# A graph-attention layer: low halves of x on VectorE, another order of loads, a tail by blocks and pairs

## The diff under test

- The low halves of x are all made on DVE: blocks 0 and 1 of a chunk before its second word, 2 and 3 after it. POOL only has the roots left.
- The next chunk's context and x are issued between a chunk's two pieces and no longer behind them. The last piece is loaded as two halves with a semaphore each, and the masks of the last chunk are made block by block.
- PE multiplies the first two blocks of the last chunk for groups 0 to 5 as they come, and the rest group by group. Before, all four blocks of the last chunk were multiplied group by group, and for the last group two more.
- Reciprocal, residual sum, root and shift handle groups 0 and 1, 2 and 3, 4 and 5 together, and 6 and 7 alone. The last group's division is on ACT.
- The bound reductions stand ahead of the last normalising on DVE, the rest of the flag's computation behind it.
- Weight vectors and biases come in one load. Seven warm-up matmuls at the start are left out; eight stand before and eight behind the first row products, as before.

```diff
-    LAG = 2
-    WARM = 7
+    TAIL = 6
+    BATCHES = ((0, 1), (2, 3), (4, 5), (6,), (7,))
...
+                if a == NP - 1:
+                    for s in range(PB):
+                        sp.dma_start(ring[:, a % NAB, s, :], adj[a][:, s, :]).then_inc(s_adjl[s], 16)
+                    return
...
             for c in range(1, NCH):
-                for a in range(c * PPC, (c + 1) * PPC):
-                    load_piece(a)
+                load_piece(c * PPC)
                 if c + 1 < NCH:
                     load_context(c + 1)
                     load_x(c + 1)
+                load_piece(c * PPC + 1)
...
-                    nc.gpsimd.tensor_tensor(xs[:, n % 2, :, :], rows, factors, ALU.mult).then_inc(s_xs, 1)
-                    n += 1
-                    pool.wait_ge(s_xs, n)
-                    nc.gpsimd.tensor_tensor(X16[:, c % NXH, s:s + 2, 1, 0:D], xs[:, (n - 1) % 2, :, :],
-                                            X16[:, c % NXH, s:s + 2, 0, 0:D], ALU.subtract).then_inc(s_plo, 1)
...
-            pe.wait_ge(s_warm, 1)
-            warm_up(WARM)
...
-                block(jb, range(G if jb < JB - CB - LAG else G - 1)).then_inc(s_mm, 1)
-
+                block(jb, range(G)).then_inc(s_mm, 1)
+            for jb in range(JB - CB, JB - PB):
+                x_high_ready(jb)
+                pe.wait_ge(s_word, jb + 1)
+                block(jb, range(TAIL))
             for g in range(G):
-                for jb in range(JB - CB - (LAG if g == G - 1 else 0), JB):
+                for jb in range(JB - PB if g < TAIL else JB - CB, JB):
...
             for c in range(1, NCH):
                 pack(c)
                 words(c * CB)
-                low(c)
+                low(c, (0, 1))
                 words(c * CB + 1)
+                low(c, (2, 3))
                 if c + 1 < NCH:
                     right_dots(c + 1)
                     clip(c + 1)
                 words(c * CB + 2)
                 words(c * CB + 3)
...
+            def reciprocal(turn, k):
+                g, e = BATCHES[k][0], BATCHES[k][-1] + 1
+                dve.wait_ge(s_grp, turn * G + e)
+                nc.vector.reciprocal(st[:, g:e, 0], ps[:, g:e, D]).then_inc(s_rd, 1)
...
+                moments(turn, 4, unscale)
+                shift(turn, 3)
+                if turn == 0:
+                    bounds_by_row()
+                dve.wait_ge(s_rstd, turn * NB + NB)
                 nc.vector.tensor_scalar(y[:, G - 1, :], y[:, G - 1, :], st[:, G - 1, 7:8], st[:, G - 1, 10:11],
                                         ALU.subtract, ALU.mult).then_inc(s_last, 1)
+                if turn == 0:
+                    bounds()
```

More of the change, by code:

```diff
@@ L20, with build @@
 EPS = 1e-5
-def build(nc, x, adj, ctx_in, w_common, w_vectors, b_both, out):
+def build(nc, x, adj, ctx_in, w_common, w_small, out):
     NCH, _, _, D = x.shape
@@ L50, in build @@
     OWN = G // CB
-    LOW = [0 if c < OWN else CB // 2 for c in range(NCH)]
-    low_done = [sum(LOW[:c]) for c in range(NCH + 1)]
-    pool_done = [sum((CB - n) // 2 for n in LOW[:c]) for c in range(NCH + 1)]
     XL = D + 8
@@ L59, in build @@
     NXH = 4
-    LAG = 2
-    WARM = 7
     FILL = 8
+    TAIL = 6
+    BATCHES = ((0, 1), (2, 3), (4, 5), (6,), (7,))
+    NB = len(BATCHES)
+    BATCH_OF = {g: k for k, batch in enumerate(BATCHES) for g in batch}
     BANK = 512
@@ L92, in build @@
         W = sb("w_common_rows", [P, HB, CIN])
-        wcol = sb("weight_vectors", [P, 2, HB])
+        wsmall = sb("weight_vectors_and_biases", [P, 2 * HB + 2])
         wrep = sb("weight_vectors_repeated", [P, 2, HB, P])
@@ L106, in build @@
         fit = sb("x_within_bounds", [P, 2 * NCH])
-        xs = sb("x_scaled", [P, 2, 2, D])
         warm = sb("warm_up", [P, BANK], F16)
@@ L113, in build @@
         Ea = sb("row_exponentials", [P, 3, G])
-        bias = sb("biases", [P, 2])
         bsum = sb("bias_sum", [P, 1])
@@ L127, in build @@
         gx = sb("general_x_scale", [P, 8])
-        power, zero = small[:, 0:1], small[:, 1:2]
+        wcol = wsmall[:, 0:2 * HB].rearrange("p (v h) -> p v h", v=2)
+        bias = wsmall[:, 2 * HB:2 * HB + 2]
+        power, zero = small[:, 4:6], small[:, 1:2]
         ps = stack.enter_context(nc.psum_tensor("accumulators", [P, G, BANK], F32))
@@ L144, in build @@
         s_w = sem("weights_in")
-        s_wc = sem("weight_vectors_in")
-        s_b = sem("biases_in")
+        s_wc = sem("weight_vectors_and_biases_in")
         s_ctx = [sem(f"context_in{k}") for k in range(NCB)]
@@ L174, in build @@
         s_keep = sem("masks_ready")
+        s_keepl = sem("last_masks_ready")
+        s_adjl = [sem(f"last_adjacency_in{k}") for k in range(PB)]
         s_half = sem("first_words_of_first_groups_ready")
@@ L179, in build @@
         s_lo = sem("x_low_ready")
-        s_xs = sem("x_scaled_by_pool")
-        s_plo = sem("x_low_ready_by_pool")
         s_sq = sem("x_squares_summed")
@@ L185, in build @@
         s_rd = sem("reciprocal_ready")
-        s_quo = sem("quotient_ready")
-        s_lquo = sem("last_quotient_ready")
+        s_quo = sem("quotients_ready")
         s_res = sem("residual_ready")
@@ L239, in load_x @@
                 if c >= OWN + NXB:
-                    sp.wait_ge(s_lo, low_done[c - NXB + 1])
-                    sp.wait_ge(s_plo, pool_done[c - NXB + 1])
+                    sp.wait_ge(s_lo, CB * (c - NXB + 1))
                     sp.wait_ge(s_sq, 2 * (c - NXB + 1))
@@ L256, in store @@
                 sp.dma_start(out[n % G], y[:, n % G, :]).then_inc(s_store, 16)
-            sp.dma_start(wcol[:, :, :], w_vectors.rearrange("v (p h) -> p v h", p=P)).then_inc(s_wc, 16)
+            sp.dma_start(wsmall[:, :], w_small[:, :]).then_inc(s_wc, 16)
             sp.dma_start(W[:, :, :], w_common.rearrange("(p h) k -> p h k", p=P)).then_inc(s_w, 16)
             load_context(0)
-            sp.dma_start(bias[:, :], b_both.broadcast_to([P, 2])).then_inc(s_b, 16)
             load_x(0)
@@ L313, in _, with roots @@
                                     pattern=[[-1, P]], channel_multiplier=1).then_inc(s_id, 1)
[L315 to L332, removed]
-                    nc.gpsimd.tensor_tensor(xs[:, n % 2, :, :], rows, factors, ALU.mult).then_inc(s_xs, 1)
-                    n += 1
-                    pool.wait_ge(s_xs, n)
-                    nc.gpsimd.tensor_tensor(X16[:, c % NXH, s:s + 2, 1, 0:D], xs[:, (n - 1) % 2, :, :],
-                                            X16[:, c % NXH, s:s + 2, 0, 0:D], ALU.subtract).then_inc(s_plo, 1)
+            def roots(turn, k):
+                g, e = BATCHES[k][0], BATCHES[k][-1] + 1
+                pool.wait_ge(s_mv, turn * G + e)
+                nc.gpsimd.tensor_scalar(st[:, g:e, 9], st[:, g:e, 8], EPS, None, ALU.add).then_inc(s_ve, 1)
+                pool.wait_ge(s_ve, turn * NB + k + 1)
+                nc.gpsimd.tensor_tensor(st[:, g:e, 10], st[:, g:e, 9], power[:, 0:e - g], ALU.pow).then_inc(s_rstd, 1)
             pool.wait_ge(s_const, 6)
-            for g in range(G):
-                roots(g)
+            for k in range(NB):
+                roots(0, k)
             pool.wait_ge(s_flag, 1)
@@ L343, in _ @@
             with pool.If(general != 0):
-                for g in range(G):
-                    roots(G + g)
+                for k in range(NB):
+                    roots(1, k)
         @block.tensor
@@ L374, in repeat_rows @@
                     m.then_inc(s_arep, 1)
+            pe.wait_ge(s_warm, 1)
             warm_up(FILL)
@@ L389, in x_low_ready @@
             def x_low_ready(jb):
[L390 to L395, removed]
+                pe.wait_ge(s_flo, jb // CB + 1)
+                pe.wait_ge(s_lo, jb + 1)
             def high_half(jb, groups):
@@ L450, in _ @@
                 pe.wait_ge(s_const, 6)
-                pe.wait_ge(s_quo, G - 1)
-                pe.wait_ge(s_lquo, 1)
+                pe.wait_ge(s_quo, G)
                 pe.wait_ge(g_acc, 2)
@@ L500, in keep_block, with keep_last @@
                 nc.scalar.activation(piece(jb), piece(jb), ACT.Relu, scale=KEEP).then_inc(s_keep0, 1)
+            def keep_last(jb):
+                a, s = divmod(jb, PB)
+                if a < NP - 1:
+                    act.wait_ge(s_adj[a % NAB], 16 * (a // NAB + 1))
+                else:
+                    act.wait_ge(s_adjl[s], 16)
+                nc.scalar.activation(piece(jb), piece(jb), ACT.Relu, scale=KEEP).then_inc(s_keepl, 1)
             def x_in(c):
@@ L525, in squares, with quotient, normalise, finish @@
                                          accum_out=SS[:, n:n + 1]).then_inc(s_sq, 1)
[L527 to L534, removed]
+            def quotient(turn, g):
+                act.wait_ge(s_rd, turn * NB + BATCH_OF[g] + 1)
+                nc.scalar.activation(y[:, g, :], ps[:, g, 0:D], ACT.Relu, scale=st[:, g, 0:1]).then_inc(s_quo, 1)
+            def normalise(turn, g):
+                act.wait_ge(s_nmr, turn * (NB - 1) + BATCH_OF[g] + 1)
```

(155 more changed lines are left out.)

## The program it belongs to

```python
in_fts = context @ W_common.T                      # context 8192x512, W_common 256x512
left   = in_fts @ w_left + b_left
right  = in_fts @ w_right + b_right
logits = left[:, None] + right[None, :]
logits = where(logits >= 0, logits, 0.2 * logits)
logits = where(adj <= 0, -inf, logits)             # adj 8192x8192, float32
y      = relu(softmax(logits, axis=-1) @ x)        # x 8192x256
out    = layernorm(x + y)
```

## Baseline

| what | value |
|---|---|
| time, median of 3 | 216.97 us (216.78 to 217.69) |
| the profiled execution | 217.3 us, span 215.2 us |
| busy of the span | PE 187.7 us, DVE 189.6 us, ACT 122.7 us, POOL 58.4 us |
| DMA, busy share and rate, 30 to 60 us | 0.99, 323 GB/s |
| DMA, 180 to 190 us | 0.55, 195 GB/s |
| DVE busy, 100 to 140 us | 36.51 us of 40 |
| PE busy, 190 to 200 us, and clock | 6.93 us of 10, 0.83 |
| word operation of DVE, mean | 1,478 ns, 60 times |
| dot product of DVE, mean | 796 ns, 64 times |

### One profiled run, no edit

How to read it: one execution, slowest core, us unless ns; L and a number is a source line. 1 busy time by engine, 2 the same in 40 slices (tenths; PEclk the granted TensorE clock), 3 DMA queues, 4 the chain that set the end, 5 groups by cost and what they waited for, 6 DMA issues and landing times.

```text
span 215.2 us, 4349 instructions; the slowest of 8 cores (212.6 to 215.2 us)
## 1 busy us (share of the span) xinstructions
PE 187.7 (87%) x1583; PEld 155.4 (72%) x1583; DVE 189.6 (88%) x442; ACT 122.7 (57%) x216; POOL 58.4 (27%) x64
## 2 busy tenths in 40 slices
PE   5818789699999999999989999999799989967960
PEld 1304577588888888888778887878588868854850
DVE  2079999999999999999699999979998999997891
ACT  2128487384857574848293938456555756660551
POOL 2002607430404040404221241406060514040461
PEclk9995999999999999999999999999999999997998
DMA  5699999999999999999999999999999999400032
GB/s 106 187 344 327 317 327 311 334 314 338 321 339 315 343 334 334 329 343 315 343 327 344 321 349 324 346 316 354 329 326 314 356 323 341 171 3 0 26 101 81
DMA packets 10953, 60.63 MB, mean 282 GB/s; under 512 B 1584, under 2 KB 2608, under 8 KB 4784
## 3 DMA queue, kind: packets, MB, share of 16 engines
q1 hardware_dynamic: 10928, 60.30, 84.8%
HBM read 59.25 MB, written 1.05 MB: 280 GB/s over the span
## 4 chain that ended last, share of the span: by engine, by line
DVE 46%; DMA 33%; PE 9%; issue 9%; SPq 1%; ACT 0%; POOLq 0%; POOL 0%; DVEq 0%
DMA context_ring<-in_ctx 28%; DVE dot_products L615 16%; DVE adjacency_words L677 15%; DVE x_pairs L669 5%; DMA biases<-in_b_both 5%; PE accumulators L383 3%; PE accumulators L387 3%; PE accumulators L384 3%; DVE adjacency_words L707 3%; SPq L248 1%; DVE row_statistics L797 1%; DVE column_words L657 1%; DVE column_words L662 1%; DVE rows_out L793 1%; DVE x_pairs L659 0%
## 5 line engine op out<-in xcount | busy, mean ns | idle before, releaser
L383 PE MATMUL accumulators<-x_pairs,adjacency_words 128*128 128x257 f16 x512 | 119.1, 275 | 11.4 <-DVE adjacency_words L677 9.6
L384 PE MATMUL accumulators<-x_pairs,adjacency_words 128*128 128x257 f16 x512 | 118.9, 275 | 0.0
L677 DVE SCALAR_TENSOR_TENSOR adjacency_words<-row_words,column_words,adjacency_words 128x1024 f32<-128x1024 f32 x60 | 87.3, 1478 | 4.1 <-ACT adjacency_words L496 3.7
L387 PE MATMUL accumulators<-x_pairs,adjacency_words 128*128 128x257 f16 x512 | 72.7, 275 | 0.5 <-POOL x_pairs L336 0.5
L383 PEld LDWEIGHTS accumulators<-x_pairs,adjacency_words 128*128 128x128 f16 x512 | 50.5, 99 | 22.7 <-issue 16.2
L496 ACT ACTIVATE adjacency_words<-adjacency_words 128x2048 f32<-128x2048 f32 x30 | 57.1, 1904 | 10.3 <-DMA adjacency_words<-in_adj 10.2
L387 PEld LDWEIGHTS accumulators<-x_pairs,adjacency_words 128*128 128x128 f16 x512 | 50.3, 98 | 7.3 <-issue 0.8
L384 PEld LDWEIGHTS accumulators<-x_pairs,adjacency_words 128*128 128x128 f16 x512 | 50.5, 99 | 6.6 <-issue 0.3
L615 DVE SCALAR_TENSOR_TENSOR dot_products<-context_ring,v_right 128x512 f32<-128x512 f32 x64 | 47.7, 796 | 1.8 <-DMA context_ring<-in_ctx 1.8
L333 POOL TENSOR_TENSOR x_scaled<-x_ring,x_factors_scaled 128x512 f32<-128x512 f32 x14 | 17.9, 1276 | 111.6 <-ACT x_pairs L514 111.6
L524 ACT ACTIVATE squares<-x_ring 128x512 f32<-128x512 f32 x28 | 17.4, 622 | 29.3 <-DMA x_ring<-in_x 29.3
(11 more groups left out here) (69 smaller groups left out, 89.7 us busy)
## 6 DMA issues: line engine op xcount, KB each, us to landing
adjacency_words<-in_adj SPq DMA_DIRECT2D x32, 1024.0 KB, 30.6
context_ring<-in_ctx SPq DMA_DIRECT2D x16, 1024.0 KB, 31.4
x_ring<-in_x SPq DMA_DIRECT2D x14, 512.0 KB, 30.5
own_x<-in_x SPq DMA_DIRECT2D x2, 512.0 KB, 15.0
out_rows<-rows_out SPq DMA_DIRECT2D x8, 128.0 KB, 2.5
w_common_rows<-in_w_common SPq DMA_DIRECT2D x1, 512.0 KB, 5.0
weight_vectors<-in_w_vectors SPq DMA_DIRECT2D x1, 2.0 KB, 2.0
biases<-in_b_both SPq DMA_DIRECT2D x1, 1.0 KB, 9.7
```

What stands on the lines that cost most here:

```text
L383: nc.tensor.matmul(ps[:, g, 0:D + 1], hi, X[:, 0, 0:D + 1], start=first, stop=False)
L384: nc.tensor.matmul(ps[:, g, 0:D + 1], lo, X[:, 0, 0:D + 1], start=False, stop=False)
L387: return nc.tensor.matmul(ps[:, g, 0:D + 1], hi, X[:, 1, 0:D + 1], start=False, stop=last)
L677: nc.vector.scalar_tensor_tensor(out=w, in0=arow[:, :], scalar=t[:, jb:jb + 1], in1=w, op0=ALU.max, op1=ALU.min).then_inc(s_word, 1)
```

## Measured

Run time went up by 2.0%.

The changed kernel takes 221.23 us (220.79 to 221.63) where the kernel before takes 216.88 us in the same comparison: a ratio of 1.020, 95% interval 1.017 to 1.024, so 4.35 us slower. The profiled execution took 220.8 us, its slowest core 218.7 us (215.2 us before).

The account below looks back on a forecast made before the run. Loads were taken to set the pace to about 186 us, then the tail, with DVE ending at about 206 instead of 211.4 us; the flag may give back up to 1 us. Sum 5.5 us less: 211.5 us, range 208 to 216.

Parts of the forecast that it names:

- The loads set the middle, and moving POOL's work to DVE costs nothing there: Middle, to about 186 us: loads set the pace; a chunk pays about 0.9 us on DVE, about even to 1 us better.
- The last word 2 us earlier: End of the loads: context and x one piece earlier and no stretch by POOL bring DVE's last word to 193.7 us.
- PE ends 6 us earlier, by fewer matmuls after the last word and no low clock: Tail on PE: some 57 matmuls left instead of 93, 4 us less, perhaps no low clock; PE ends near 200 us.
- DVE then needs 8.7 us for eight groups: Tail on DVE: pairs cost about 8.7 us from 196 us; with root, last normalising and first bound reductions, about 206 us.
- The late flag overlaps the last store: End of the kernel: the flag follows the last rows, overlaps their store and may give back up to 1 us.
- The named way to the other side: Middle: DVE waits for squares behind a mask on ACT, 0.5 us in 14 chunks, 7 us, for 218.5 us; slower 0.09.

## Afterwards

### Why the prediction was wrong

The forecast was 211.5 us, faster by 5.5 us; measured were 221.23 us, slower by 4.35 us. The main cause: the change's new tail loses more in two places than PE gains. On ACT, quotients stand behind normalisings, so that DVE waits (4.3 us in the trace, 3.9 us back when the quotients were moved forward alone). And the flag is set after the last rows, so that PE's branch on it, of 3.6 us, can start only then (2.3 us in the traces, 3.0 us back when the flag was moved forward alone). With both undone and all else as changed, the kernel took 212.31 us against 218.2 us for the changed one and 213.94 us for the one before: the loss became a gain of 0.9% (0.5 to 1.3%). Of the forecast's steps the tail was 5.0 us too short (12.3 us from the last word to the last rows, measured 17.3 us), the last word at least 1.3 us too early, and the flag, at nothing in the sum, 2.3 us too cheap.

- **The loads set the middle, and moving POOL's work to DVE costs nothing there: right.** DVE became 13.6 us less busy, and the loads still ran to about 184 us. The Trainium skill's page "SBUF — State Buffer", section "Who interferes with whom", says that a DVE instruction with two SBUF inputs and a GpSimd instruction that reads SBUF block each other by an exclusive lock. The trace agrees: once POOL had left, words went from 1,478 to 1,282 ns and dots from 796 to 686 ns on average, and the longest word from 2,182 to 1,286 ns.
- **The last word 2 us earlier: too much.** It came 0.7 us earlier in the first comparison (194.5 to 193.8 us, medians of the cores) and no earlier on another chip, where the kernel before, with a late flag as its only change, had it at 191.2 us and the changed kernel with an early flag at 191.6 us. The term left out the waits for the squares, which the forecast named only as its other side; with the squares moved forward on ACT the word came at 190.3 us.
- **PE ends 6 us earlier, by fewer matmuls after the last word and no low clock: mechanism right, size off.** It ended 4.7 us earlier, at 201.8 us. Its clock stayed high after the last word, where before it was granted 0.56 of full speed from 196 to 198 us on the slowest core, that is, it was mostly at the lower level, 1.2 GHz. The starting point was misread: the row at 206.05 us is the reciprocal of the last group but one, and PE ended at 208.0 us on that core. And PE was behind when the last word came: 8.0 us of work were left, not the 6.3 us of 57 matmuls. On the slowest core it had not been idle from 180 us on, on the others for at most 0.6 us.
- **DVE then needs 8.7 us for eight groups and, with the root and the last normalising, sets the end 10 us after its start: the step that failed.** The durations were right: with the quotients first the tail took 10.6 us from the first reciprocal to the last rows. But the estimate let DVE run with no wait and never laid ACT's list beside it. In the changed kernel this stretch took 14.7 us, 1.4 us longer than with single groups (13.3 us). The Trainium skill's page "Perfetto Trace Analysis", section "Optimizing Scalar/DVE Operations", says that larger operations can raise throughput if the engine is saturated. The trace agrees: a pair's sum takes 0.67 us against 2 x 0.41 us, but in the changed kernel DVE was not saturated, as it waited 4.3 us in this stretch, and the gain was lost.
- **The late flag overlaps the last store and costs at most 1 us: this step failed too, it cost 2.3 us.** The end came 3.8 us after the last rows with the early flag and 6.1 us with the late one. The flag was set only 1.5 us after the last rows; the forecast had no term for what follows it, a load of the flag (0.5 us) and PE's branch (3.6 us on the slowest core). In the kernel before PE took that branch of 4.0 us from 206.6 us on, while DVE was still at the rows.
- **The named way to the other side (squares behind the mask, 0.5 us in each chunk, 7 us in all, for 218.5 us): the wait was there, its price was not.** DVE waited 18.2 us for squares. Moving the squares forward alone gave about 1.3 us, which is not clear of noise, since the wait moved to the masks (15.0 us) and so to the loads. That its 218.5 us lie nearer to the measured time than the forecast is luck.

With both repairs the gain was 0.9%, not the forecast's 2.5%: the last word gained nothing that is confirmed, and the tail took 13.3 us where the forecast had 12.3 us. The change's other parts (the start, the order of loads, the last chunk's masks) were not tested one by one.

### What to carry to other kernels

When a tail alternates between two in-order engines, write both lists side by side and ask of each instruction what stands ahead of it on the other engine: put what feeds the partner (here the quotients) before what only finishes (the normalisings and stores). Keep anything that all engines must read before they can end, such as a flag, in an earlier wait, so that the branches on it overlap other work, and look at the distance from the last useful operation to the end of the span, engine by engine. A wait of 18 us in a list was worth about 1.3 us, which is not clear of noise, and one of 4.3 us was worth 4: a wait's price is set by what would end last without it, not by its length.

### What was not expected of the hardware

- A branch on a one-word flag is not small on PE. In the changed kernel the flag was set 1.5 us after the last rows, each engine loaded it in 0.47 to 0.55 us, and the branch took 0.04 to 0.08 us on four engines and 3.6 us on PE (slowest core). On all cores of all the kernels run here PE's branch took 3.3 to 4.3 us, wherever it stood. No run shows what it spends the time on.
- With the early flag DVE sets the end: from the end of its branch to its last row before the engines meet lay 2.8 to 3.9 us on the 16 cores of the kernel before and of the changed one with the early flag. The traces show nothing on DVE in that time, so its cause is open too.
- PE's granted clock fell on six of the eight cores of the kernel before when it had waited for words one after another. On the slowest core PE was busy 0.46 us of the 2 us from 192 us on and 0.59 us of the next 2 us, and then ran below the full clock for about 4 us although it was fully busy. Rows of windows of PE (window, its length, busy us, matmuls, granted clock, DMA share, GB/s), of the kernel before:

```profile
192.00:194.00 2.00, 0.46 (x3) 1.00 0.00 0
194.00:196.00 2.00, 0.59 (x5) 1.00 0.00 0
196.00:198.00 2.00, 2.00 (x12) 0.56 0.00 0
198.00:200.00 2.00, 2.00 (x12) 0.58 0.00 0
200.00:202.00 2.00, 2.00 (x21) 1.00 0.00 0
```

In 2 us it did 12 matmuls instead of 21, so some 18 matmuls, or 2 us, were lost in two windows. Two cores (0 and 7) waited much the same, one of them busy 0.49 and 0.96 us of two windows of 2 us, and kept the full clock; there the last matmul came 10.5 us after the last word, on the other six 11.7 to 13.1 us. The changed kernel, which gives PE the first two blocks of the last chunk as they come, shows none of it on any core (here the slowest):

```profile
194.00:196.00 2.00, 2.00 (x20) 1.00 0.00 0
196.00:198.00 2.00, 2.00 (x20) 1.00 0.00 0
```
